# One scheduled transformer block on one core: other SBUF placings of three matmul inputs, and other chunks for double banks and weight generation

### What does this kernel compute?

```python
# layer 1: attention, then swiglu (D = 256, D_HID = 1024, 16 heads of 16)
xn = _ada_rmsnorm(x, t, attn_gamma_w, attn_beta_w)
q, k, v = split(xn @ W_q.T), split(xn @ W_k.T), split(xn @ W_v.T)
x = x + a_alpha * (attention(q, k, v) @ W_o.T)
h = _ada_rmsnorm(x, t, ffn_gamma_w, ffn_beta_w)
x = x + f_alpha * (silu(h @ gate_w.T) * (h @ hidden_w.T) @ out_w.T + out_b)
# layer 2: weights of its own for every batch
Wd_b = Wd + ((h_lang @ Wdd.T + bdd) * 0.1).reshape(B, BN, D)
Wu_b = Wu + ((h_lang @ Wdu.T + bdu) * 0.1).reshape(B, D, BN)
x = x + relu(x @ Wd_b.T + bd) @ Wu_b.T + bu
```

### Which lines change?

Five things differ. `wscale` and `row_rstd` are allocated 32 bytes longer each, so w1 moves by 32 bytes and all that is allocated behind `row_rstd` moves by 64. Attention's first input starts 32 elements (128 bytes) further into the buffer that it shares with swiglu, and is contiguous there. Swiglu's second input lies behind a lead of 48 elements, and `g_hi` behind a lead of 32; what is allocated behind them moves too. The first swiglu tile alternates banks for its chunks 0 to 6 and not 0 to 4; its generation, which writes banks 2 and 3, waits for the gated values of chunk 5. In the other tiles the pairs are generated after other chunks: with the first input buffer after chunks 2 and 5 (before 1, 4, 7), with the second after 0, 3 and 6 (before 2 and 5), and in tile 6 after 1, 4, 7 (before 0, 3, 6).

```diff
--- before.py
+++ after.py
@@ -118,7 +118,7 @@
             ident=sb("ident", [P, P]),
             vecs=sb("vecs", [P, 16]),
             rstd0=sb("rstd0", [P, T // P]),
-            wscale=sb("wscale", [P, 8]),
+            wscale=sb("wscale", [P, 16]),
         )
         w1_hi = sb("w1_hi", [P, W1], FP32R)
         with ExitStack() as c0:
@@ -130,7 +130,8 @@
         core["mlp_sems"] = {n: ctx.enter_context(nc.semaphore("m_" + n)) for n in "xn_done h_done h_hi_done h_ready".split()}
 
         core["att_in"] = core["mlp_in"][:].rearrange("p h t -> p (h t)")[:, 0:DH * GT1].rearrange("p (h t) -> p h t", h=DH)
-        core["att_parts"] = [[parts[0][:, :, 0:GT1]] for parts in core["mlp_parts"]]
+        core["att_parts"] = [[parts[0][:].rearrange("p h t -> p (h t)")[:, 32:32 + DH * GT1].rearrange("p (h t) -> p h t", h=DH)]
+                             for parts in core["mlp_parts"]]
         core["att_sems"] = {n: ctx.enter_context(nc.semaphore("att_" + n)) for n in
                             "xn_done h_done h_hi_done h_ready passed".split()}
         core["softmax"] = [sb(name, [P, 2, 16]) for name in ("mx", "rsum", "rec")]
@@ -138,7 +139,7 @@
         core["gen_cond"] = [sb(name, [P, B]) for name in ("gen_cond", "gen_factors")]
 
         core["stat_loaded"] = ctx.enter_context(nc.semaphore("stat_loaded"))
-        core["rows"] = [sb("row_squares", [P, T // P]), sb("row_rstd", [P, 4])]
+        core["rows"] = [sb("row_squares", [P, T // P]), sb("row_rstd", [P, 12])[:, 0:4]]
         core["rstd_row"] = nc.dram_tensor("rstd_row", [T], FP32, kind="Internal").ap()
         adapter_w = nc.dram_tensor("adapter_w", [B, P * GEN_N], FP32, kind="Internal").ap()
         base_w = nc.dram_tensor("base_w", [2, P // 2 * GEN_N], FP32, kind="Internal").ap()
@@ -746,6 +747,7 @@
     GBS = GTS // L
     NS = T // GTS
     KEPT = 4
+    LEAD1, LEADG = (48, 0), (32, 0)
     PEELED = 8
     x, cond, stat, vecs, wscale = core["x"], core["cond"], core["stat"], core["vecs"], core["wscale"]
     w1 = core["w1"]
@@ -776,12 +778,13 @@
             spare = sb("centred", [P, DH, GTS], FP32, cx)
             other_inner = sb("other_inner", [P, GTS], FP32, cx)
         for part, name in enumerate(("mlp_in_hi1", "mlp_in_lo1")):
-            core["mlp_parts"][part].append(sb(name, [P, DH, GTS], FP32R))
+            core["mlp_parts"][part].append(sb(name, [P, LEAD1[part] + DH * GTS], FP32R)[:, LEAD1[part]:].rearrange("p (h t) -> p h t", h=DH))
         own = [sb(f"weight_slot{i}", [P, SLOT]) for i in range(2)]
         ya = sb("y_alpha2", [P, DH, GTS])
         silu, g = sb("silu", [P, 2, GTS]), sb("g", [P, 2, GTS])
         with ExitStack() as cg:
-            gs = [sb("g_hi", [P, 2, GTS], FP32R, cg), sb("g_lo", [P, 2, GTS], FP32R, cg)]
+            gs = [sb(name, [P, LEADG[part] + 2 * GTS], FP32R, cg)[:, LEADG[part]:].rearrange("p (k t) -> p k t", k=2)
+                  for part, name in enumerate(("g_hi", "g_lo"))]
         slots = weight_slots(core, own, gen_space)
         hyper, made = (ap[:].rearrange("p (k c n) -> p k c n", k=2, c=2) for ap in gen_space)
         base, delta_bias = ya[:, 0, :], ya[:, 1, :]
@@ -866,8 +869,8 @@
 
             t = s.at(1)
             if not isinstance(t, int):
-                return {f: (s.turns, (6 if s.slot(1, 2) else 3) + i) for i, f in enumerate((2, 5) if s.slot(1, 2) else (1, 4, 7))}
-            first, chunks = {0: (0, (6,)), 1: (1, (2, 6)), 6: (13, (0, 3, 6)), 7: (16, ())}[t]
+                return {f: (s.turns, (5 if s.slot(1, 2) else 3) + i) for i, f in enumerate((0, 3, 6) if s.slot(1, 2) else (2, 5))}
+            first, chunks = {0: (0, (6,)), 1: (1, (2, 6)), 6: (13, (1, 4, 7)), 7: (16, ())}[t]
             return {f: (0, first + i) for i, f in enumerate(chunks)}
 
         def pair_number(turn, first):
@@ -878,7 +881,7 @@
 
         def chunk_bank(s, f, i):
 
-            return bank[2 * (f % 2) + i if s.first_tile(1) and f < 5 else i]
+            return bank[2 * (f % 2) + i if s.first_tile(1) and f < 7 else i]
 
         @block.sync
         def _(sp):
@@ -1184,7 +1187,7 @@
                 k, u = s.slot(1, 2), s.at(1) * FC + f
                 if f == 0:
                     pe.wait_ge(S["h_ready"], s.at(1) + 1)
-                doubled = s.first_tile(1) and f < 5
+                doubled = s.first_tile(1) and f < 7
                 if doubled:
                     wait(pe, S["g_done"], u - 1 if f >= 2 else 0)
                 for i in both:
@@ -1237,6 +1240,7 @@
                     pe.wait_ge(A["ot_done"], NA)
                     pe.wait_ge(A["ya_done"], NA)
                     pe.wait_ge(S["factors_ready"], 1)
+                    pe.wait_ge(S["g_done"], 6)
                 for k in range(2):
                     pe.wait_ge(hyper_loaded[k], 16 * pair + 16)
                 wait(pe, S["gen_copied"], 2 * pair)
```

### What did one profiled run look like?

One profiled execution on the slowest core, in us unless ns is written; L12 is line 12 of the kernel. 1 busy time (PEld: TensorE's weight loads), 2 busy tenths in 40 slices (PEclk: granted clock), 3 DMA queues, 4 the chain that ended last, 5 costly groups with the idle time before them and its releaser, 6 DMA issues.

```text
span 758.4 us, 18754 instructions
## 1 busy us (share of the span) xinstructions
PE 738.4 (97%) x6756; PEld 602.6 (79%) x6756; DVE 522.7 (69%) x769; ACT 357.5 (47%) x693; POOL 424.0 (56%) x417
## 2 busy tenths in 40 slices
PE   8999999999999899999999999999999999999995
PEld 6888888888888799999987777677777776788883
DVE  3877777777789888888884564746465645543567
ACT  4444444444447678888874333323242323223454
POOL 3656656565777988999987414233333233100576
PEclk9999999999999999999999999999999999999998
DMA  8955444444432100000004455686747676696563
GB/s 246 285 106 105 105 111 103 101 107 118 118 77 52 46 3 2 3 0 0 3 3 125 155 175 180 185 263 212 218 167 222 231 220 187 207 333 252 199 220 125
DMA packets 80812, 105.58 MB, mean 139 GB/s; under 512 B 39761, under 2 KB 53297, under 8 KB 80625
## 3 DMA queue, kind: packets, MB, share of 16 engines
q1 hardware_dynamic: 79600, 103.19, 45.7%
q10 hardware_dynamic: 1152, 1.59, 0.8%
HBM read 75.09 MB, written 21.26 MB: 127 GB/s over the span
## 4 chain that ended last, share of the span: by engine, by line
PE 86%; POOL 4%; DVE 3%; issue 2%; DMA 2%; SPq 1%; ACT 1%; DVEq 0%; POOLq 0%; ACTq 0%
PE banks L1197 22%; PE banks L434 22%; PE banks L1227 12%; PE banks L1043 4%; PE banks L1248 4%; PE banks L451 4%; PE banks L1120 3%; PE banks L1078 3%; PE banks L1161 2%; PE banks L1102 2%; PE banks L1136 2%; PE banks L1851 2%; DMA x_sb<-in_x_t 2%; PE banks L1841 2%; PE banks L1830 1%
## 5 line engine op out<-in xcount | busy, mean ns | idle before, releaser
L1578 DVE TENSOR_TENSOR g<-banks,silu 128x512 f32<-128x512 f32 x64 | 44.1, 690 | 85.1 <-PE banks L1197 57.8
L1582 DVE TENSOR_TENSOR g_lo<-g,g_hi 128x512 fp32r<-128x512 f32 x64 | 54.6, 853 | 47.6 <-ACT g_hi L1418 47.6
L1412 ACT ACTIVATE silu<-banks 128x512 f32<-128x512 f32 x64 | 38.2, 596 | 101.5 <-PE banks L1197 101.5
L1418 ACT ACTIVATE g_hi<-g 128x512 fp32r<-128x512 f32 x64 | 40.4, 632 | 96.5 <-DVE g L1578 95.5
L434 PE MATMUL banks<-up_hi,xs_hi 128*128 128x512 f32 x256 | 82.0, 401 | 2.5 <-POOL xs_lo L363 1.3
L1197 PE MATMUL banks<-mlp_in_hi,w_hi 128*128 128x512 f32 x252 | 79.2, 395 | 1.2 <-ACT silu L1412 1.2
L434 PE MATMUL banks<-up_lo,xs_hi 128*128 128x512 f32 x256 | 79.4, 391 | 0.1
L434 PE MATMUL banks<-up_hi,xs_lo 128*128 128x512 f32 x256 | 79.2, 391 | 0.0
L1197 PE MATMUL banks<-mlp_in_lo,w_hi 128*128 128x512 f32 x252 | 78.7, 393 | 0.0
L1197 PE MATMUL banks<-mlp_in_hi,w_lo 128*128 128x512 f32 x252 | 78.6, 393 | 0.0
L658 DVE SCALAR_TENSOR_TENSOR h<-banks,rstd,gelu 128x512 f32<-128x512 f32 x64 | 47.9, 749 | 35.6 <-ACT gelu L551 35.5
(11 more groups left out here) (213 smaller groups left out, 1821.1 us busy)
## 6 DMA issues: line engine op xcount, KB each, us to landing
gen_hyper<-in_gen_t SPq DMA_DIRECT2D x32, 512.0 KB, 4.1
gen_made<-base_w SPq DMA_DIRECT2D x64, 256.0 KB, 4.3
adapter_w<-gen_made SPq DMA_DIRECT2D x64, 256.0 KB, 4.1
tokens<-in_x_tok SPq DMA_DIRECT2D x32, 128.0 KB, 2.3
w_stage<-in_w_t SPq DMA_DIRECT2D x32, 128.0 KB, 2.3
tokens_again<-in_x_tok SPq DMA_DIRECT2D x32, 128.0 KB, 2.2
weight_slot<-adapter_w SPq DMA_DIRECT2D x4, 1024.0 KB, 9.1
x_sb<-in_x_t SPq DMA_DIRECT2D x7, 512.0 KB, 7.1
```

What stands on the lines that cost most here:

```text
L1412: nc.scalar.activation(silu[:, f % 2, :], chunk_bank(s, f, 0)[:, :], ACT.Silu).then_inc(S["silu_done"], 1)
L1418: nc.scalar.activation(gs[0][:, f % 2, :], g[:, f % 2, :], ACT.Copy).then_inc(S["g_hi_done"], 1)
L1578: nc.vector.tensor_tensor(g[:, f % 2, :], chunk_bank(s, f, 1)[:, :], silu[:, f % 2, :], ALU.mult).then_inc(S["g_done"], 1)
L1582: nc.vector.tensor_tensor(gs[1][:, f % 2, :], g[:, f % 2, :], gs[0][:, f % 2, :].bitcast(FP32), ALU.subtract).then_inc(S["g_ready"], 1)
```

### How fast was the old version?

| | before |
|---|---|
| time, median of 3 runs | 760.51 us (760.49 to 761.48) |
| time of the profiled execution | 760.3 us |
| its span | 758.4 us |
| TensorE matmul busy | 738.4 us (97%) |
| VectorE busy | 522.7 us (69%) |
| GpSimd busy | 424.0 us (56%) |
| ScalarE busy | 357.5 us (47%) |
| share of the chain that ended last: TensorE / GpSimd / VectorE | 86% / 4% / 3% |

### Did it help?

The kernel needs nearly the same time, 0.31% less.

| | before | after |
|---|---|---|
| time, median of 11 runs each | 760.67 us (759.21 to 761.61) | 758.16 us (756.75 to 758.96) |
| ratio, 95% interval | | 0.9969 (0.996 to 0.9977) |
| profiled execution / its span | 760.3 / 758.4 us | 758.96 / 756.8 us |
| swiglu stage | 305.88 us (391.26 to 697.14) | 304.10 us (391.54 to 695.64) |
| last transpose of layer 0 to swiglu's second chunk | 153.45 us | 153.51 us |

The change made the kernel faster by 0.31%, about 2.4 us, where 4.7 us had been forecast. The "swiglu stage" here runs from the start of hidden chunk 1 of tile 0 to the start of the first matmuls of the next layer; the difference of the two profiled stages is 1.8 us. The stretch ahead of it, attention, has not become shorter. Executions of one kernel spread over some 2 us, so the stages of the traces carry more of what follows than the spans do.

The account below looks back on a forecast made before the run. TensorE was taken to bound attention and swiglu; 1.9 (second input) + 1.2 (g) + 0.9 (attention) + 0.7 (banks) = 4.7 us, so 760.5 - 4.7 = 755.8 us, range 752.0 to 759.4 us.

Parts of the forecast that it names:

- TensorE bounds the touched stages: Attention and swiglu: TensorE hardly idles and the chain of waits runs mostly over it, so matmul start pace and few waits count.
- the move of attention's first input: Attention: matmuls from the moved first input take the second's pace, 8 tiles x 36 matmuls x 3 ns, giving 0.9 us.
- the 3 ns: Attention: matmuls from the first input last 282 ns, from the second 279; the move was to gain this difference per matmul.
- Second input takes the first's pace, 1.9 us: Swiglu hidden chunks: from the second buffer 2.80 us, from the first 2.74; at the first's pace 32 x 0.06 = 1.9 us.
- g's term, 1.2 us: Swiglu: 64 output chunks of 1.37 us instead of 1.40 would give 1.9 us; counted as 1.2, its new distance being unseen.
- Generation keeps its number and spacing, and should cost nothing: Swiglu: moved generations cost nothing; the last pair comes one chunk later, before a tile where the weight loads have room.
- Extra banks, 0.7 us kept of a wait of 1.2: First swiglu tile: the 1.2 us silu wait before chunk 5 goes, output chunk 4 waits for g_lo, about 0.7 us kept.

### Why the prediction had the direction right and the size wrong

**Main cause.** The kernel got faster, by 2.5 us and not by the 4.7 forecast, mainly because swiglu's second input left its place 32 bytes off a multiple of 256 bytes from the weights w1. Swiglu goes through 8 tiles of 8 chunks; a hidden chunk (the 12 matmuls for gate and hidden) from the second input, which every other tile reads, took 2.80 us before and about 2.75 after. The placings alone, with the old chunks for generation and banks, took swiglu from 305.88 to 303.07 us and the kernel to 757.33 us. It gained only half of what was forecast because the gated values g were put where the output chunks (6 matmuls each) hardly gain, because the moved generations left longer waits for y_alpha (the step on VectorE that reads a tile's finished output from its banks), and because faster matmuls gave attention no time. A single lead ahead of the second input of the old kernel, which puts both it and g on a multiple of 256 bytes from w1, took the kernel to 755.66 us (ratio 0.9937).

**TensorE bounds the touched stages: right for swiglu, wrong for attention.** From this premise the move of attention's first input was to give 0.9 us. In attention the summed matmul durations filled 100% of the time, but matmuls overlap, so this figure can't tell a full engine from one with gaps. GpSimd was busy for 87 of 90 us there. With attention's first input put back at its old place, its matmuls started 119.6 ns apart instead of 118.6, and the attention stretch took 153.57 instead of 153.51 us (153.45 in the kernel before). Of the forecast 0.9 us nothing came: the matmuls gained a third of the 3 ns, and the wall time none of it. That GpSimd sets the pace there is argued from its 87 us and was not tested.

**Second input takes the first's pace, 1.9 us: right mechanism.** 32 chunks x (2.80 - 2.75) = 1.6 us. The cause was tested without moving w1: the one lead alone brought these chunks to 2.72 us. It moved g as well, but in the kernel before g lay at one place for all tiles, and the chunks of the second input took 2.80 us while those of the first took 2.74. The input's own alignment is not the cause either: by the built programs it lay 128 bytes past a multiple of 256 both before and after the change, with w1 96 bytes past one before and 128 after. The reason given, that the input has to lie on a multiple of 256 bytes, was too narrow: 64 bytes off it, in the changed kernel without its two leads, they took 2.74 us. Of the three places tried for this input only 32 bytes off is slow.

**g's term, 1.2 us: mis-sized, and the first step that failed.** I gave g part of the gain although its new distance, 128 bytes, stood in no row. Its plain output chunks went from 1.401 to 1.392 us, and the 15 behind a generation did not gain (1.505 and 1.508 us), so that all the output chunks of tiles 1 to 7 gave 0.3 us. With g at 0 bytes the plain ones took 1.360 us and those behind a generation 1.491, and together they gave 1.7 us. With g at 0 bytes, the hidden chunks of the first input, which had not moved at all, also went from 2.74 to 2.72: in the kernel before, pairs of matmuls of such a chunk started 0.46 to 0.47 us apart behind a slow output chunk and 0.45 us apart at its end, and behind a fast output chunk they start 0.45 us apart throughout. That a slow group slows the start of the next one is argued from this and was not tested by itself.

**"Generation keeps its number and spacing, and should cost nothing": wrong, and the other step that failed.** A generation (16 matmuls of 64x512) makes weights of the third layer between two chunks. Number and spacing were kept, but not the neighbours. Output chunk 0 of a tile overwrites the banks that y_alpha of the tile before still reads. y_alpha stands behind g_lo on VectorE, which at that place took not 0.7 us but 1.6 to 1.7 in the tiles that waited before and 1.8 to 2.0 in those that wait now, while GpSimd prepares the next input. A generation of 1.88 us between hidden chunk 1 and output chunk 0 hides that wait.

The move took it away in tiles 2 and 4 and made up for it in tiles 3 and 5. There one now stands after hidden chunk 0 and holds back the last output chunk of the tile before, so that in tile 3 g_lo has ended (512.37 us) when y_alpha is free to start (512.60). But the new waits are longer. Before, output chunk 0 of tiles 1, 3 and 5 started 3.46, 3.33 and 3.42 us after hidden chunk 1, which takes 2.80, so 1.8 us too late in all; afterwards that of tiles 1, 2 and 4 started 3.54, 3.74 and 3.74 us after it, at 2.73 for the chunk 2.8 us too late: 1.0 us more. The profile's own waits for y_alpha say the same, 1.3 and 2.3 us. With the new chunks for generation and banks and no placing changed they were 2.1 us. With the generations of the tiles with the first input after chunks 1 and 4 instead of 2 and 5, they fell to 0.6 us, the stage from 304.10 to 301.87 us, and the kernel to 756.6 us. The place of the generations is not all that sets these waits: with the old places they were 1.3 us before, 0.9 with the placings alone and 2.0 with the one lead alone.

The Trainium skill, "SBUF — State Buffer", section "SBUF: two separate sides", says that a VectorE operation with two inputs in SBUF and a GpSimd operation that reads SBUF lock each other out for a whole instruction. The trace agrees: g_lo, both inputs in SBUF, started at 549.93 beside a GpSimd operation that ended at 551.39, and ended 0.54 us after it; the product g, with one input in PSUM, took its 0.69 us beside GpSimd as well. Not every overlap costs time, though: beside a GpSimd operation with a single input in SBUF (396.12 to 397.65 us in the kernel before) g_lo took 0.69 us too.

```profile
396.12 1.53 POOL L970 TENSOR_SCALAR y_alpha<-y_alpha 128x512 f32<-128x512 f32 x1
...
396.92 0.69 DVE L1582 TENSOR_TENSOR g_lo<-g,g_hi 128x512 fp32r<-128x512 f32 x1 [1.94 <-ACT g_hi L1418]
```

**Extra banks, 0.7 us kept of a wait of 1.2: right.** The first tile's wait for silu went and its output chunk 4 waits 0.6 us for g_lo, as forecast, and tile 0 took 0.7 us less; with the old placings this and the new waits for y_alpha cancel, and the new chunks alone took 760.5 us (ratio 1.0003).

**The sum.** 1.6 (second input) + 0.3 (output chunks) + 0.7 (tile 0, the banks) + 0.2 (hidden chunks of the first input) + 0 (attention) - 1.0 (generation) = 1.8 us, which is what the two traces show for the stage, 305.88 - 304.10. Forecast were 1.9, 1.2, 0.7, nothing, 0.9 and nothing. The medians differ by 2.5 us; the remaining 0.7 us lies within the spread of the executions, 759.21 to 761.61 and 756.75 to 758.96 us, and no stage of the traces shows it.

The parts don't simply add up: the placings alone gave 2.8 us, as with the old chunks the waits for y_alpha also fell (to 0.9 us), and the new chunks cost 1.0 us on top of them but nothing by themselves.

**Left open.** Why a distance of 32 bytes is slow, and why the pace of g's chunks differs over its four distances, is not shown. A chunk's pace is not a matter of its own distance alone: the first input kept its distance of 0 in all kernels, and its plain chunks took 2.74 us before, 2.77 with the leads taken out, and 2.72 with the one lead; and with g 64 bytes off, its chunks took 1.373 us in tiles of the second input and 1.390 in tiles of the first. Nor is 32 bytes off slow everywhere: in attention's matmuls of 128x256 in the kernel before, those from the second input, 32 bytes off, started 116.9 ns apart, and those from the first, at 0, started 119.6 ns apart; but there the two buffers also differ in layout. Moving w1 by its 32 bytes with all distances kept was not tried; runs with w1 at the old place reached the fastest pace, so it isn't needed for it.

### What carries over to other kernels?

When TensorE is the bound, read the distance between matmul starts for each operand's buffer: two buffers of the same shape with different paces are a lead to follow, and padding an allocation by a few bytes is a one-line trial. Put each operand at a distance that a trace already shows to be fast for the same matmuls, and give an untried one no gain. Before moving filler work, list what each piece hides where it stands: a wait that it covers comes back when it moves, even if count and spacing stay. And call an engine the bound only from gaps between starts or from a wait that ends last, not from a busy share of overlapping durations.

### What did the runs show of the hardware?

Matmuls of 128x512 with fp32r operands, at a granted clock of full speed (the 2.4 GHz level) throughout the stage, started 1.401 / 6 = 0.234 us apart with the moving operand g 32 bytes off a multiple of 256 from the weights, 0.232 us at 128, 0.229 or 0.232 at 64 (by the input of the chunks between) and 1.360 / 6 = 0.227 at 0. The Trainium skill, "TensorE: Matmul & The Clock Gate", section "Step-by-step: what each phase is for", says that loading the next weights takes no SBUF read bandwidth from the running matmul. No run here shows whether the reads of weights and input meet; the pace does change with the relative address of the two operands. Its section "Back-to-back issue gap" gives about 216 ns for a single matmul of 512 columns and about 131 ns in a stream with weight loads; the starts here stand 227 to 234 ns apart, so the measurement decides.
